# Forty embedding tables put into one DRAM tensor, with the field offsets added on the chip

## The chip, the cores and the metric

One Trainium2 chip, one of its cores. The metric is the device time of one execution in microseconds (us), the median of several runs; lower is better. The core's engines run their own instruction streams and meet through semaphores: TensorE (PE in the profile, its weight loads PEld), VectorE (DVE), ScalarE (ACT), GpSimd (POOL) and SyncE (SP). In this kernel SP issues the plain DMAs, and POOL issues the indirect DMAs that gather table rows by index.

## The reference

A recommendation model on a batch of 512. For each of 40 fields a row of 32 floats is fetched by id; every pair of fields (780 of them) is multiplied through its own 32 x 32 matrix; the pair values go through a dense layer to 16, a layer norm, and, with 16 context features, through three dense layers.

```python
e = stack([tbl_f[ids[:, f]] for f in range(40)], axis=1)     # 512 x 40 x 32
t = einsum('bpe,pef->bpf', e[:, idx_i, :], W)                # W: 780 x 32 x 32
p = einsum('bpf,bpf->bp', t, e[:, idx_j, :])
h = layer_norm(p @ dense_w + dense_b)                        # 512 x 16
x = concat([h, dense_ctx])                                   # 512 x 32
out = relu(relu(x @ W1 + b1) @ W2 + b2) @ W3                 # 512 x 1
```

The lines above are shortened. Six tables have 125,000 rows, the others 1,000 to 12,500; together they have 756,500 rows.

## The kernel before

The batch is worked on in two halves of 256, each as TH = 2 tiles of 128 samples. The 40 fields form G = 10 groups of R = 4, so there are 20 (half, group) steps g = 0 to 19, ten for each half. For each g, POOL issues eight indirect DMAs (L285), one for each tile and field: 128 rows of 128 bytes, fetched by the 128 ids in one column of `ids_sb`, into `emb`, a ring of RING = 6 groups. Each adds 16 to `gathered[g]`. POOL has nothing else to do: 160 gathers in the order of g, the first after a wait for `ids_in` (L275), and from g = 6 on a wait before each group that its ring place has been read (L280, L281). In that order each gather reads another table than the gather before it.

When a group has landed, PE turns it (`turn`, L501, into `x_ps[1]`), DVE splits it into a high and a low part (`split_group`, L427 and L431), and PE spreads the parts (`spread_parts`, L515); ACT copies the results to SBUF (L315, L306). PE waits for the gather in `turn`, DVE in `split_group`.

Before the main loop the pair matrices are prepared in 14 chunks (the W stage): SP loads a chunk into `early` (L251), DVE and ACT split it (L400, L407, L361), PE spreads it over the array (L594, L596), ACT and DVE copy it out (L366, L413). The first three groups are turned between the chunks.

The main loop then walks `ORDER`: for each half, for J = 0 to 9, for I = 0 to J, one step of matmuls (L617, the pair products of group I with group J), a multiply on DVE (L485) and, two steps later, the sum matmuls (L530). Group J has J + 1 steps, so early groups of a half give PE little work and late ones much. The top layers of the first half run between the steps of the second; those of the second half run at the end.

At the start SP issues the loads of `ids` (L245), of the identity (L246) and of the first chunks (L251). DVE begins with six memsets (L459 to L464), the last of which raises `memset_done`; ACT waits for it before its first activation (L345), and then copies the identity (L348, L351), on which PE's first matmul depends (`ident_kept`).

Of the kernel before, what the change touches and what calls it, by code (L numbers as in the profile page):

```python
# [18 lines left out]
B, F, E, D = 512, 40, 32, 16  # L19
# [3 lines left out]
P = 128  # L23
BT = B // P
# [12 lines left out]
RING = 6  # L37
# [1 line left out]
HIGH_BITS = 0xFFFFF000  # L39


def build(nc, ids, tables, w_nat, w_dense, dense_b, gamma, beta, ctx_in, w1, b1, w2, b2, w3,
          ident_in, sel_in, out):
    fp32, f32r, i32, u32 = mybir.dt.float32, mybir.dt.float32r, mybir.dt.int32, mybir.dt.uint32
    ALU, ACT, AX = mybir.AluOpType, mybir.ActivationFunctionType, mybir.AxisListType

    with ExitStack() as ctx:
        def sb(name, shape, dt=fp32):
            return ctx.enter_context(nc.sbuf_tensor(name, shape, dt))
# [4 lines left out]
        def sem(name):  # L54
            return ctx.enter_context(nc.semaphore(name))
# [7 lines left out]
        emb = sb("emb", [P, RING, TH, R, E])  # L63
        emb_high = sb("emb_high", [P, TH, R, E])
        emb_parts = sb("emb_parts", [P, TH, R, 2, E], f32r)
        wd_sb = sb("wd_sb", [P, NBR * R, D])
        prod = sb("prod", [P, PRODS, R, BH])
        ids_sb = sb("ids_sb", [P, F, BT], i32)
        ident_r = sb("ident_r", [P, P], f32r)

# [39 lines left out]
        top_ps = psum("top_ps", [P, BH])  # L110

        ids_in = sem("ids_in")
        gathered = [sem(f"gathered{g}") for g in range(HALVES * G)]
        w_in = [sem(f"w_in{i}") for i in range(RAW)]
        w_high_ready = sem("w_high_ready")
# [70 lines left out]
        def chunk_rows(c):  # L186
            return min(CR, NBR - c * CR)
# [55 lines left out]
        @block.sync  # L243
        def _(sp):
            sp.dma_start(ids_sb[:], ids).then_inc(ids_in, 16)  # L245
            sp.dma_start(ident_raw, ident_in).then_inc(ident_in_sb, 16)  # L246
            for c in range(NC):
                if c >= RAW:

                    sp.wait_ge(w_split, c - RAW + 1)  # L250
                sp.dma_start(w_raw[:, c % RAW, 0:chunk_rows(c) * P],  # L251
                             w_nat[:, c * CR * P:(c * CR + chunk_rows(c)) * P]).then_inc(w_in[c % RAW], 16)
            for j in range(R):
                sp.dma_start(wd_sb[j * E:(j + 1) * E].rearrange("p k d -> p (k d)"),
                             w_dense[j:j + 1, :].to_broadcast([E, NBR * R * D])).then_inc(consts_in, 16)

            sp.wait_ge(memset_done, 1)

            sp.wait_ge(w_split, NC)
            for dst, src in ((sel[:], sel_in), (db_sb[0:D], dense_b), (gcol[0:D], gamma),  # L260
                             (bcol[0:D], beta), (w1_sb[:], w1), (b1_sb[:], b1),
                             (w2_sb, w2.rearrange("(k p) n -> p k n", p=P)), (b2_sb[:], b2),
                             (w3_sb[:], w3),
                             (cat[:, :, D:], ctx_in.rearrange("(t p) c -> p t c", p=P))):
                sp.dma_start(dst, src).then_inc(top_in, 16)

            sp.wait_ge(y_kept, HALVES)
            sp.dma_start(out, y_sb.rearrange("p h b -> p (h b)")).then_inc(stored, 16)

            sp.wait_ge(stored, 16)  # L270

        @block.gpsimd
        def _(pool):

            pool.wait_ge(ids_in, 16)  # L275
            for g in range(NG):
                half, J = divmod(g, G)
                if g >= RING:

                    pool.wait_ge(x_split, g - RING + 1)  # L280
                    pool.wait_ge(turned, g - RING + 1)  # L281
                for t in range(TH):
                    for r in range(R):
                        f = J * R + r
                        pool.indirect_dma_start(  # L285
                            emb[:, g % RING, t, r, :], None, tables[f],
                            bass.IndirectOffsetOnAxis(ap=ids_sb[:, f, half * TH + t:half * TH + t + 1], axis=0),
                        ).then_inc(gathered[g], 16)

# [101 lines left out]
        def _(dve):  # L391
# [41 lines left out]
            def top(half, piece, c=0, k=0):  # L433
# [17 lines left out]
                if piece == "scale":  # L451
# [4 lines left out]
                    dve.tensor_tensor(cat[:, half * TH:(half + 1) * TH, 0:D], h_sb[:],  # L456
                                      rstd[:].unsqueeze(2).to_broadcast([P, TH, D]), ALU.mult).then_inc(cat_ready, 1)

            dve.memset(spread[:].bitcast(fp32), 0.0)  # L459
            dve.memset(hT_ps[:], 0.0)  # L460
            dve.memset(db_sb[:], 0.0)
# [10 lines left out]
            for s, (half, J, I) in enumerate(ORDER):  # L472
                g = half * G + J
# [205 lines left out]
```

## Time and profile before

| what | us |
|---|---|
| median of 3 runs | 237.98 (237.68 to 238.3) |
| span of the profiled execution, first to last instruction | 236.4 |
| what lies around the span, as median less span | 1.58 |
| POOL busy in the span (160 gathers) | 153.1 |
| PE busy | 205.9 |
| DVE busy | 172.0 |
| ACT busy | 98.4 |

The profiled execution has no timed figure of its own beside its span; its time is taken as the median. Busy time counts instructions, not the time between them that an engine's sequencer needs: the profile calls that idle time "issue" where nothing that it shows ended it. A row of the timeline reads: start, duration, engine, line, operation, result <- sources, count, and in brackets the idle time before it and what ended it. PEclk is the granted TensorE clock as a share of 2.4 GHz.

### The profile page before, as it was taken

The numbers are of one execution on the slowest core, as the hardware profiler recorded it, in microseconds if no ns is written. First come the engines' busy times: TensorE is split into PE (matmuls) and PEld (weight loads), VectorE is DVE, ScalarE is ACT, GpSimd is POOL, SyncE is SP. The second block draws the span as 40 slices with busy tenths as digits, with TensorE's granted clock in tenths as the row PEclk, the third lists the DMA queues.
The fourth block names the chain that finished last, engine by engine and source line by source line (L and its number), as shares of the span: only waits on it lengthen the run. The fifth ranks groups of instructions, "written<-read, shape, count | busy, mean of one in ns | idle before, by whom it ended". The sixth has DMA issues, their size and how long they took to land.

```text
span 236.4 us, 4062 instructions
## 1 busy us (share of the span) xinstructions
PE 205.9 (87%) x1560; PEld 123.2 (52%) x1560; DVE 172.0 (73%) x217; ACT 98.4 (42%) x194; POOL 153.3 (65%) x164
## 2 busy tenths in 40 slices
PE   0898696989698999999977599869979999999996
PEld 0666564754354545555545165454545565655463
DVE  4598494699767989999935257837859898989810
ACT  5669789744414314040265041513515140413052
POOL 4777777777777777777777777777777777400000
PEclk9999798899979999999975757967999999999999
DMA  5453369240010000000000000000000000000000
GB/s 177 130 141 106 103 136 215 45 107 15 15 14 14 13 17 14 11 18 14 17 11 14 14 14 14 14 14 14 15 14 14 15 15 12 14 0 3 0 0 0
DMA packets 9412, 9.07 MB, mean 38 GB/s; under 512 B 4113, under 2 KB 7569, under 8 KB 9266
## 3 DMA queue, kind: packets, MB, share of 16 engines
q1 hardware_dynamic: 4274, 6.19, 9.8%
q0 software_dynamic: 5120, 2.63, 6.6%
q8 instruction: 12, 0.20, 0.3%
q14 instruction: 6, 0.05, 0.1%
HBM read 8.81 MB, written 0.00 MB: 37 GB/s over the span
## 4 chain that ended last, share of the span: by engine, by line
POOL 55%; PE 23%; issue 18%; DMA 2%; DVE 1%; ACT 0%; POOLq 0%; DVEq 0%
POOL emb L285 55%; PE t_ps L617 8%; PE hT_ps L530 7%; PE x_ps L569 2%; PE top_ps L569 1%; DMA emb<-tbl,ids_sb 1%; PE x_ps L515 1%; PE t_ps L559 1%; DMA ids_sb<-ids 1%; DVE prod L485 1%; PE x_ps L501 1%; PE top_ps L559 1%; PE top_ps L577 0%; PE hT_ps L577 0%; PE top_ps L543 0%
## 5 line engine op out<-in xcount | busy, mean ns | idle before, releaser
L285 POOL DMA_INDIRECT emb<-tbl,ids_sb x160 | 153.1, 957 | 50.9 <-issue 48.5
L485 DVE TENSOR_TENSOR prod<-t_ps,xT 128x1024 f32<-128x1024 f32 (+1 forms) x110 | 128.2, 1174 | 27.7 <-PE t_ps L617 27.1
L617 PE MATMUL t_ps<-x_stack,w_stack 128*128 128x256 f32 x420 | 83.1, 322 | 1.2 <-ACT x_stack L306 0.9
L617 PEld LDWEIGHTS t_ps<-x_stack,w_stack 128*128 128x128 f32 x420 | 61.4, 204 | 33.9 <-issue 17.4
L530 PE MATMUL hT_ps<-prod,wd_sb 128*16 128x256 f32 x840 | 73.0, 406 | 0.1
L306 ACT ACTIVATE x_stack<-x_ps 64x512 fp32r<-64x512 f32 x80 | 47.3, 591 | 17.2 <-PE x_ps L515 15.7
L594 PE MATMUL t_ps<-x_stack,spread 128*128 128x512 f32 (+1 forms) x56 | 25.5, 456 | 12.4 <-ACT w_stack L366 6.5
L298 ACT ACTIVATE emb_parts<-emb_high 128x256 fp32r<-128x256 f32 x20 | 8.3, 416 | 49.0 <-DVE emb_high L427 49.0
L596 PE MATMUL t_ps<-x_stack,spread 128*128 128x512 f32 (+1 forms) x56 | 24.4, 436 | 0.0
L530 PEld LDWEIGHTS hT_ps<-prod,wd_sb 128*16 128x16 f32 x840 | 14.6, 96 | 16.5 <-issue 2.7
L594 PEld LDWEIGHTS t_ps<-x_stack,spread 128*128 128x128 f32 x56 | 12.2, 218 | 18.9 <-ACT x_stack L361 9.0
L413 DVE CAST w_stack<-t_ps 128x512 fp32r<-128x512 f32 (+1 forms) x21 | 13.7, 674 | 11.0 <-PE t_ps L596 10.7
L315 ACT ACTIVATE xT<-x_ps 128x256 f32<-128x256 f32 x20 | 7.7, 383 | 29.7 <-PE x_ps L501 29.6
L366 ACT ACTIVATE w_stack<-t_ps 128x512 fp32r<-128x512 f32 (+1 forms) x35 | 18.6, 587 | 1.1 <-PE t_ps L596 1.1
L515 PE MATMUL x_ps<-ident_r,emb_parts 128*128 128x128 f32 x80 | 14.3, 306 | 5.2 <-DVE emb_parts L431 3.0
L515 PEld LDWEIGHTS x_ps<-ident_r,emb_parts 128*128 128x128 f32 x80 | 11.7, 210 | 13.0 <-DVE emb_parts L431 8.5
L501 PE MATMUL x_ps<-ident_r,emb 128*128 128x128 f32 x40 | 9.5, 324 | 9.7 <-DMA emb<-tbl,ids_sb 9.7
L501 PEld LDWEIGHTS x_ps<-ident_r,emb 128*128 128x128 f32 x40 | 4.6, 153 | 17.9 <-DMA emb<-tbl,ids_sb 13.4
L596 PEld LDWEIGHTS t_ps<-x_stack,spread 128*128 128x128 f32 x56 | 12.3, 219 | 1.8
L427 DVE TENSOR_SCALAR emb_high<-emb 128x256 uint32<-128x256 uint32 x20 | 5.7, 286 | 9.0 <-DMA emb<-tbl,ids_sb 9.0
L361 ACT ACTIVATE x_stack<-early 128x512 fp32r<-128x512 f32 (+1 forms) x14 | 8.8, 626 | 8.3 <-DVE early L400 8.0
L407 DVE TENSOR_TENSOR x_stack<-early 128x512 fp32r<-128x512 f32 (+1 forms) x14 | 9.8, 697 | 0.5
(48 smaller groups left out, 58.6 us busy)
## 6 DMA issues: line engine op xcount, KB each, us to landing
early<-w_nat SPq DMA_DIRECT2D x13, 256.0 KB, 2.7
emb<-tbl,ids_sb POOLq DMA_INDIRECT x160, 2.3
wd_sb<-w_dense SPq DMA_DIRECT2D x4, 440.0 KB, 8.3
early<-w SPq DMA_DIRECT2D x1, 512.0 KB
early<-w_nat SPq DMA_DIRECT2D x1, 192.0 KB
ids_sb<-ids SPq DMA_DIRECT2D x1, 80.0 KB, 1.9
emb_high<-ident_in SPq DMA_DIRECT2D x1, 64.0 KB, 1.9
w_sb<-w SPq DMA_DIRECT2D x1, 64.0 KB
```

What stands on the lines that cost most here:

```text
L285: pool.indirect_dma_start(emb[:, g % RING, t, r, :], None, tables[f], bass.IndirectOffsetOnAxis(ap=ids_sb[:, f, half * TH + t:half * TH + ...
L306: act.activation(x_stack[place * 2 * E:(place + 1) * 2 * E, g % G, u::2, :], x_ps[0][u * 2 * E:(u + 1) * 2 * E], ACT.Copy).then_inc(x_kept, 1)
L366: act.activation(dst, src, ACT.Copy).then_inc(w_kept["act"], 1)
L407: dve.tensor_tensor(w_low_r[:, c % 2, cols], w_raw[:, c % RAW, cols], w_high[:, c % 2, cols], ALU.subtract).then_inc(w_split, 1)
L413: dve.tensor_copy(dst, src).then_inc(w_kept["dve"], 1)
L485: dve.tensor_tensor(prod[:, s % PRODS, 0:n, :], t_ps[s % 2][:, 0:n, :], xT[:, g % XT:g % XT + 1, :].to_broadcast([P, n, BH]), ALU.mult).th ...
L501: last = pe.transpose(x_ps[1][:, 0, t * P:(t + 1) * P], emb[:, g % RING, t].rearrange("p r e -> p (r e)"), ident)
L515: last = pe.matmul(x_ps[0][:, r // 2, t * P:(t + 1) * P], emb_parts[:, t, r:r + 2].rearrange("p r s e -> p (r s e)"), ident_r[:], start=Tr ...
L530: last = pe.matmul(hT_ps[q * E:q * E + D, half, :], wd_sb[:, row * R + q, :], prod[:, s % PRODS, q, :], start=row == (0 if q < R - 1 else ...
L594: pe.matmul(w_bank(q)[:, cols], spread[:, 4 * q + 2:4 * q + 6, :].rearrange("p s e -> p (s e)"), w_high_r[:, c % 2, cols], start=True, sto ...
L596: pe.matmul(w_bank(q)[:, cols], spread[:, 4 * q:4 * q + 4, :].rearrange("p s e -> p (s e)"), w_low_r[:, c % 2, cols], start=False, stop=Tr ...
L617: last = pe.matmul(t_ps[s % 2][:, q, :], w_stack[:, q, row, :], x_stack[:, I, q, :], start=True, stop=True)
```

## The change

The 40 tables are joined into one DRAM tensor `table` of 756,500 rows before the launch, and all 160 gathers name it as their source. Ids stay relative to their field as they come in; a second small input, `base_in`, holds for every partition, field and tile the first row of that field in `table` (int32, 128 x 160, as large as the ids). SP loads it behind the ids into a view of `prod` (a buffer of the main loop that is unused until then), DVE adds it to `ids_sb` in place, and POOL's first gather waits for that add (`rows_ready`) where it waited for the ids. The add is DVE's first instruction; the memsets stand behind it.

```diff
+        base_sb = prod[:, 0].rearrange("p q b -> p (q b)")[:, 0:F * BT].bitcast(i32).rearrange("p (f t) -> p f t", t=BT)
...
             sp.dma_start(ids_sb[:], ids).then_inc(ids_in, 16)
+            sp.dma_start(base_sb, base_in).then_inc(base_in_sb, 16)
             sp.dma_start(ident_raw, ident_in).then_inc(ident_in_sb, 16)
...
-            pool.wait_ge(ids_in, 16)
+            pool.wait_ge(rows_ready, 1)
             for g in range(NG):
...
                         pool.indirect_dma_start(
-                            emb[:, g % RING, t, r, :], None, tables[f],
+                            emb[:, g % RING, t, r, :], None, table,
                             bass.IndirectOffsetOnAxis(ap=ids_sb[:, f, half * TH + t:half * TH + t + 1], axis=0),
                         ).then_inc(gathered[g], 16)
...
+
+            dve.wait_ge(ids_in, 16)
+            dve.wait_ge(base_in_sb, 16)
+            dve.tensor_tensor(ids_sb[:], ids_sb[:], base_sb, ALU.add).then_inc(rows_ready, 1)
             dve.memset(spread[:].bitcast(fp32), 0.0)
...
-    for f in range(F):
-        arrays[f"tbl_{f}"] = a[f"tbl_{f}"]
+    arrays["table"] = np.concatenate([a[f"tbl_{f}"] for f in range(F)], axis=0)
+    first = np.cumsum([0] + [a[f"tbl_{f}"].shape[0] for f in range(F - 1)]).astype(np.int32)
+    arrays["base_in"] = np.ascontiguousarray(np.broadcast_to(first[None, :, None], (P, F, BT)))
```

POOL's stream at the start, before the change (`tbl_0` to `tbl_5` are the tables of fields 0 to 5):

```order
L285 DMA emb<-tbl_0,ids_sb 128x32 [waits ids_in]
L285 DMA emb<-tbl_1,ids_sb 128x32
L285 DMA emb<-tbl_2,ids_sb 128x32
L285 DMA emb<-tbl_3,ids_sb 128x32
L285 DMA emb<-tbl_0,ids_sb 128x32
L285 DMA emb<-tbl_1,ids_sb 128x32
L285 DMA emb<-tbl_2,ids_sb 128x32
L285 DMA emb<-tbl_3,ids_sb 128x32
L285 DMA emb<-tbl_4,ids_sb 128x32
L285 DMA emb<-tbl_5,ids_sb 128x32
```

The same place in the changed kernel (equal rows are drawn together):

```order
L289 DMA emb<-table,ids_sb 128x32 [waits rows_ready]
L289 DMA emb<-table,ids_sb 128x32 x47
L289 DMA emb<-table,ids_sb 128x32 [waits turned,x_split]
L289 DMA emb<-table,ids_sb 128x32 x7
L289 DMA emb<-table,ids_sb 128x32 [waits turned,x_split]
```

The number and order of the gathers and the waits for ring places are as before; the source and the first wait are others, and no instruction stands between two gathers in either.

DVE's stream at the start, before the change, up to the first chunk of the W stage:

```order
L459 MEMSET spread 128x576
L460 MEMSET hT_ps 128x512
L461 MEMSET db_sb 128x1
L462 MEMSET gcol 32x1
L463 MEMSET bcol 32x1
L464 MEMSET eps 128x1
L400 TENSOR_SCALAR early<-early 128x512 [waits w_in0]
L407 TENSOR_TENSOR x_stack<-early 128x512 [waits w_high_ready]
```

The same place in the changed kernel:

```order
L466 ISA ids_sb<-ids_sb,prod 128x320 [waits base_in_sb,ids_in]
L467 MEMSET spread 128x576
L468 MEMSET hT_ps 128x512
L469 MEMSET db_sb 128x1
L470 MEMSET gcol 32x1
L471 MEMSET bcol 32x1
L472 MEMSET eps 128x1
L404 TENSOR_SCALAR early<-early 128x512 [waits w_in0]
L411 TENSOR_TENSOR x_stack<-early 128x512 [waits w_high_ready]
```

The int32 add is built as one instruction over 320 halves of 16 bits a partition, and the six memsets, which waited for nothing, now stand behind its two waits.

SP's stream at the start, before the change:

```order
L245 DMA ids_sb<-ids 128x160
L246 DMA emb_high<-ident_in 128x128
L251 DMA early<-w_nat 128x512 x4
L251 DMA early<-w_nat 128x512 [waits w_split] x9
L251 DMA early<-w_nat 128x384 [waits w_split]
```

And in the changed kernel:

```order
L248 DMA ids_sb<-ids 128x160
L249 DMA prod<-base_in 128x160
L250 DMA emb_high<-ident_in 128x128
L255 DMA early<-w_nat 128x512 x4
L255 DMA early<-w_nat 128x512 [waits w_split] x9
L255 DMA early<-w_nat 128x384 [waits w_split]
```

The new load takes the place of the identity's, and everything behind it on SP moves by one issue.

## Rows read from the trace of the kernel before

**Rows 1.** The page: the span, POOL in 40 slices, the group of the gathers.

```profile
span 236.4 us, 4062 instructions
...
POOL 4777777777777777777777777777777777400000
...
L285 POOL DMA_INDIRECT emb<-tbl,ids_sb x160 | 153.1, 957 | 50.9 <-issue 48.5
```

**Rows 2.** The gathers by source line: durations (ns); who waited (us, times).

```profile
L285 POOL DMA_INDIRECT emb<-tbl,ids_sb x160: 940/944/1185, 2.9 to 203.5; - x160
...
  PEld x_ps L501: 13.4, 8
  PE x_ps L501: 9.7, 6
```

**Rows 3.** The timeline of POOL: first gathers, one long gather.

```profile
2.93 1.08 POOL L285 DMA_INDIRECT emb<-tbl,ids_sb  x1 [2.48 <-DMA ids_sb<-ids]
...
5.56 0.94 POOL L285 DMA_INDIRECT emb<-tbl,ids_sb  x1 [0.30 <-issue]
...
117.63 1.18 POOL L285 DMA_INDIRECT emb<-tbl,ids_sb  x1 [0.30 <-issue]
```

**Rows 4.** The chain that ended last: start, us, what; its beginning and around 169 to 175.

```profile
0.74 1.92 DMA ids_sb<-ids
2.66 0.27 issue
...
169.17 0.27 issue
...
173.19 2.37 DMA emb<-tbl,ids_sb
...
175.60 0.44 PE x_ps L501 x2
```

**Rows 5.** The timeline of PE: `turn` of groups 5 and 17.

```profile
65.00 0.44 PE L501 MATMUL x_ps<-ident_r,emb 128*128 128x128 f32 x2 [1.80 <-DMA emb<-tbl,ids_sb]
...
185.92 0.44 PE L501 MATMUL x_ps<-ident_r,emb 128*128 128x128 f32 x2
```

**Rows 6.** One stretch: PE, PEld, DVE, ACT, POOL busy, PEclk, DMA share, GB/s.

```profile
180.00:190.00 10.00, 10.00 (x95) 5.32 (x95) 8.94 (x10) 3.18 (x7) 7.56 (x9) 1.00 0.09 14
```

**Rows 7.** The timeline of all engines over the first 7 us.

```profile
0.74 1.28 ACT L345 ACT_TABLE_LOAD   x1 [0.74 <-PEq L672]
...
0.93 0.54 DVE L459 MEMSET spread<- 128x576 f32 x1 [0.93 <-PEq L672]
1.19 0.41 SPq L246 DMA_DIRECT2D emb_high<-ident_in  x1
...
2.12 0.06 DVE L464 MEMSET eps<- 128x1 f32 x1
2.21 0.20 ACT L345 ACTIVATE std<-eps 128x1 f32<-128x1 f32 x1 [0.18 <-DVE eps L464]
...
3.07 0.31 ACT L348 ACTIVATE ident_r<-emb_high 128x128 fp32r<-128x128 f32 x1 [0.66 <-DMA emb_high<-ident_in]
3.29 1.07 ACT L351 ACTIVATE spread<-emb_high 32x64 fp32r<-32x64 f32 x4
...
4.98 0.63 ACT L361 ACTIVATE x_stack<-early 128x512 fp32r<-128x512 f32 x1 [0.62 <-DVE early L400]
...
5.58 0.43 DVE L400 TENSOR_SCALAR early<-early 128x512 uint32<-128x512 uint32 x1
...
5.81 0.76 PE L594 MATMUL t_ps<-x_stack,spread 128*128 128x512 f32 x1 [5.81 <-DVE x_stack L407]
```

**Rows 8.** DVE's two-input instructions by line (ns) and one in the timeline.

```profile
L448 DVE TENSOR_TENSOR sq<-h_sb x2: 193/193/193, 144.4 to 225.2; 128x32 f32<-128x32 f32 x2
...
L431 DVE TENSOR_TENSOR emb_parts<-emb,emb_high x20: 424/426/457, 19.3 to 215.5; 128x256 fp32r<-128x256 f32 x20
...
117.57 0.43 DVE L431 TENSOR_TENSOR emb_parts<-emb,emb_high 128x256 fp32r<-128x256 f32 x1
```

More of the change, by code:

```diff
@@ L39, with build @@
 HIGH_BITS = 0xFFFFF000
-def build(nc, ids, tables, w_nat, w_dense, dense_b, gamma, beta, ctx_in, w1, b1, w2, b2, w3,
+def build(nc, ids, base_in, table, w_nat, w_dense, dense_b, gamma, beta, ctx_in, w1, b1, w2, b2, w3,
           ident_in, sel_in, out):
@@ L112, in build @@
         ids_in = sem("ids_in")
+        base_in_sb = sem("base_in_sb")
+        rows_ready = sem("rows_ready")
         gathered = [sem(f"gathered{g}") for g in range(HALVES * G)]
@@ L674 @@
     out = nc.dram_tensor("out", (B, 1), mybir.dt.float32, kind="ExternalOutput").ap()
-    tables = [ap.pop(f"tbl_{f}") for f in range(F)]
-    build(nc, tables=tables, out=out.rearrange("b o -> o b"), **ap)
+    build(nc, out=out.rearrange("b o -> o b"), **ap)
     r = run_bass_kernel_spmd(nc, [arrays], core_ids=[0])
```

## The prediction

> **What bounds the kernel now.** I read the page first, then the gathers by their source line, then the chain that ended last, and last the timelines of the engines that meet the gathers. POOL is busy at the same share, seven tenths, in nearly every slice until 204 us [rows 1]. That is no engine with time to spare: by source line, 160 gathers run from 2.9 to 203.5 us, each 944 ns in the median [rows 2], and all the idle time between them, 48.5 us, ends with nothing but "issue" [rows 1]. So a gather takes 0.94 us and its dispatch 0.30 us, one about every 1.25 us [rows 3], and no wait for a ring place ever holds POOL up. From its first gather on POOL's stream is rigid: whatever moves that gather moves all.
>
> Does the end hang on this stream? The chain says so up to one point: it begins with the load of the ids, goes through POOL's gathers, and leaves them at the one of 173.19, whose rows land 2.37 us later and release `turn` at 175.60 [rows 4]. This is the last gather of g = 16 (135 gathers before it). From there on the chain is PE work: `turn` of g = 17 at 185.92 has no wait in its row [rows 5], and PE is busy all of the stretch around it, at a granted clock of 1.00, that is 2.4 GHz [rows 6]. So a delay of POOL's first gather passes in full to the end; a faster pace of the gathers would pass until PE had no more waits. What PE waited for gathers is 13.4 us at its weight loads and 9.7 us at its matmuls [rows 2]; a weight load and its matmul stand behind the same landing, so these overlap, and I take 13.4 us as all that PE could win back.
>
> **The change part by part.** *The gathers.* Neither their number, their rows, their bytes nor what stands between them changes. No row shows two gathers in succession from one table, so the trace does not show the price of the switch. Its upper bound is the whole dispatch of 0.30 us, its lower bound nothing. I take nothing: the dispatch before the first gather, which follows no table, is 0.27 us (from 2.66 to 2.93), and after a wait for a ring place it is 0.27 us too [rows 4]. The source as a table of 756,500 rows should not matter for the duration: tables of 1,000 and of 125,000 rows share the minimum and median of 940 and 944 ns [rows 2].
>
> *The start of the gathers.* Before: the ids' load begins at 0.74, takes 1.92 us, and POOL begins at 2.93 after 0.27 us of dispatch [rows 4]. After: the base is SP's second load, in the slot in which the identity's began, 1.19 [rows 7]. It has the bytes of the ids, so I give it their 1.92 us: it lands at 3.11. (The identity, begun at 1.19, let ACT begin at 3.07 [rows 7], so this is near.) DVE begins 0.04 us later, as PE did behind the landing at 175.56 (173.19 + 2.37), at 3.15. The add has no row. Two-input instructions of DVE take 193 ns for 32 elements a partition and 426 for 256 [rows 8], that is 0.16 us and 1.04 ns for each element. The add has 160 words or 320 halves: 0.33 or 0.49 us. Which of the two the engine counts no row tells; I take 0.33, since an int32 word has the bytes of the float that these rows count, and keep 0.49 as a bound. The add ends at 3.48; a semaphore between engines costs 0.03 us (DVE's memset ends at 2.18, ACT begins at 2.21 [rows 7]); with 0.27 us of dispatch POOL's first gather begins at 3.78 instead of 2.93: **0.85 us later**. With halves it is 1.01. The lower end, with an add as short as 193 ns, is 0.71. For the upper end I let the add take 0.49 and lengthen one gather from 0.94 to 1.18, the worst of the 160 but for 5 ns [rows 2, 3]: 1.25.
>
> That last bound has a reason. The long gather of 117.63 ran beside DVE's L431 of 117.57, which has two SBUF inputs [rows 3, 8]; one at 5.56 beside L400 of 5.58, with one input, took 0.94 [rows 3, 7]. In the new order the memsets run under the first gather; they have no input, so I add nothing for them in the sum. The Trainium skill, SBUF — State Buffer, section "Who interferes with whom", says that a VectorE instruction with two SBUF inputs contends with a GpSimd instruction that reads SBUF. The rows agree, with 1.18 against 0.94. By that rule the add itself could hold up a gather, but here it ends before the first one begins, so the sum by the rule is 0.85 us again, and 1.09 if the memsets did what L431 does.
>
> *DVE's memsets and what waits behind them.* They ran from 0.93 to 2.18, covered by the wait for the first chunk. They now wait for ids and base and run from 3.48 to 4.73. ACT's first activation waits for the last of them, and ACT's identity copies stand behind it in its order: the copies began at 3.07 and ended at 4.36 (3.29 + 1.07), and now begin near 4.98 and end near 6.27. ACT's first chunk copy then begins at 6.27, not 4.98, and PE's first matmul near 6.93, not 5.81: 1.1 us later [rows 7]. SP's chunk loads move by only 0.45 us. What hides this is PE's wait for g = 5: `turn` at 65.00 stood 1.80 us behind a landing that itself moves by 0.85 [rows 5], so PE still waits there some 1.80 - 1.1 + 0.85 = 1.5 us. Without that cover it would cost 1.1 in place of 0.85 us, not both.
>
> *The sum.* +0.85 us on a span of 236.4 [rows 1] gives 237.25; with the 1.58 us around it, the median of 237.98 becomes **238.8**. A difference of about 0.3%, 0.71 us here, is what a measurement of this kernel can tell from no change. The forecast is not far above that.
>
> **The rivals.**
> *The switch of the table costs.* If part of each dispatch, or of the 0.94 us, is a lookup made when the source changes, one source removes it. For it: the dispatch stands before all 160 gathers, and each of them but the first follows another table. Against it: the 0.27 us at the start and after ring waits, where a lookup of another table changed nothing, and the evenness, since tables used a second time four gathers later pay the same 0.30. The price: 135 gathers precede the deciding one, so 6.3 ns a gather pay for the delay (0.85 / 135), and at 12 ns the kernel is faster by more than 0.3%. If the whole 0.27 us went, POOL would be 36 us earlier at that gather, more than PE's waits; the gain would end at their 13.4 us, a time near 224.6.
>
> *Too small to be seen.* The add is near its lower end, or long gathers fall more luckily: all 160 together lie 153.1 - 160 x 0.944 = 2.1 us over the median [rows 1, 2], and a shifted DVE can move some tenths of that either way. The time would be near 238.4.
>
> *The W stage ends late and matters.* If ACT and PE keep 1.1 to 1.3 us of delay past g = 5, the time is 239.1 to 239.3. Against it stands the wait of 1.80 us there.
>
> *The add brings a load of its program.* The built program shows it as no ordinary add. ACT's table load took 1.28 us [rows 7]; as much in front of the add would give 238.83 + 1.28 = 240.1. No load instruction stands in DVE's new rows.
>
> **How the numbers follow.** The sum as worked out, 0.53 (238.7 to 239.3 by its own bounds); too small to be seen, 0.25; the switch costs, 0.12, of which 0.11 are faster by more than 0.3%; the W stage, 0.06; the program's load, 0.04. Slower is 0.53 + 0.06 + 0.04 = 0.63, the same 0.25 + 0.01 = 0.26, faster 0.11. The range leaves out the gain by the switch below and the program's load above, 0.16 together, and runs from the lowest of "too small" to above the W stage: 238.0 to 239.6.
>
> **What would show it.** Right: POOL's first gather at 3.7 to 4.0, the 160 at 944 ns in the median with 0.30 us between, the last near 204.4; `turn` of g = 16 still waiting, near 176.4. PE's first matmul near 6.9, with PE's wait at g = 5 still there. Wrong: idle time at "issue" far from 48.5 us, or a median far from 944 ns, in either direction; a first gather past 4.5; or a chain that no longer leaves POOL at g = 16.

## The result, and the profile after

The changed kernel takes 239.23 us (median of 4 runs, 239.05 to 239.39) against 237.86 us for the kernel before in the same measurement (237.68 to 238.3): a ratio of 1.0056, with a 95% interval of 1.0042 to 1.007. By the ratio it is slower by 1.33 us (1.0 to 1.7; the two medians differ by 1.37), where 0.85 us were forecast. 239.23 lies in the range; the direction is the likeliest one of the three; the size is half as large again.

The page of the changed kernel, with the lines that answer to [rows 1]:

```profile
span 237.6 us, 4065 instructions
...
POOL 2777777777777777777777777777777777500000
...
L289 POOL DMA_INDIRECT emb<-table,ids_sb x160 | 153.0, 956 | 52.3 <-issue 48.5
```

The gathers by their source line, as in [rows 2]:

```profile
L289 POOL DMA_INDIRECT emb<-table,ids_sb x160: 940/944/1159, 4.3 to 204.8; - x160
...
  issue: 48.5, 159
  DVE ids_sb L466: 3.9, 1
...
  PEld x_ps L509: 16.1, 8
  PE x_ps L509: 12.4, 6
```

The reader is to see two things. The pace did not move: minimum and median are 940 and 944 ns as before, the sum is 153.0 us where it was 153.1, and the dispatch between gathers is 48.5 us in both. What moved is the start: POOL's first gather begins at 4.3 instead of 2.9 us, behind the add.

The chain that ended last, at its beginning, shows what that start is made of (compare [rows 4]; a row is start, us, what):

```profile
0.74 0.39 SPq L248
...
1.19 2.38 DMA prod<-base_in
3.57 0.03 issue
3.60 0.02 DVEq L465
3.62 0.09 issue
3.71 0.34 DVE ids_sb L466
4.04 0.27 issue
4.32 1.08 POOL emb L289
```

The load of the offsets is issued at 1.19, as expected, but takes 2.38 us. DVE then needs 0.14 us to start (0.03, 0.02 and 0.09), the add takes 0.33, and POOL's dispatch 0.27. Before, the same gather began at 2.93: it is 1.39 us late here, not 0.85.

From its timeline, the first memset and the first matmul, `turn` of g = 5, 15, 16 and 17, and between them the last gather of g = 16:

```profile
4.10 0.54 DVE L467 MEMSET spread<- 128x576 f32 x1
...
7.52 0.77 PE L602 MATMUL t_ps<-x_stack,spread 128*128 128x512 f32 x1 [7.52 <-ACT x_stack L365]
...
66.52 0.44 PE L509 MATMUL x_ps<-ident_r,emb 128*128 128x128 f32 x2 [2.37 <-DMA emb<-table,ids_sb]
...
166.66 0.44 PE L509 MATMUL x_ps<-ident_r,emb 128*128 128x128 f32 x2 [1.20 <-DMA emb<-table,ids_sb]
...
174.32 0.95 POOL L289 DMA_INDIRECT emb<-table,ids_sb  x1 [0.30 <-issue]
...
176.65 0.44 PE L509 MATMUL x_ps<-ident_r,emb 128*128 128x128 f32 x2
...
186.97 0.44 PE L509 MATMUL x_ps<-ident_r,emb 128*128 128x128 f32 x2
```

That last gather stood at 173.19 [rows 4] and now stands at 174.32, 1.13 us later: of the 1.39 us, 0.26 were won back on the way, where fewer or shorter long gathers stood. `turn` of g = 16 moved from 175.60 to 176.65, that of g = 17 from 185.92 [rows 5] to 186.97, both by 1.05 us, and the span grew from 236.4 to 237.6. (What lies around the span is 1.75 to 1.86 us in every later execution for which both are known, and not the 1.58 of the table of before; that moves the level of a forecast and not its difference.)

### The profile page after: what moved, and what is told of

Same layout as the page of the kernel before. It is cut to its first block, busy times and chain, and to the rows that moved or that the text cites. A ratio compares the mean times of both kernels' runs of the same rounds, so it can differ in the third digit from the quotient of the medians.

```text
span 237.6 us, 4065 instructions
## 1 busy us (share of the span) xinstructions
PE 203.3 (86%) x1560; PEld 121.9 (51%) x1560; DVE 172.6 (73%) x218; ACT 98.2 (41%) x194; POOL 153.2 (64%) x164
## 4 chain that ended last, share of the span: by engine, by line
POOL 51%; PE 27%; issue 17%; DMA 2%; DVE 2%; ACT 0%; SPq 0%; POOLq 0%; DVEq 0%
POOL emb L289 51%; PE t_ps L625 10%; PE hT_ps L538 9%; PE x_ps L577 2%; PE x_ps L523 1%; PE top_ps L577 1%; DMA prod<-base_in 1%; DMA emb<-table,ids_sb 1%; PE t_ps L567 1%; PE x_ps L509 1%; PE top_ps L567 1%; DVE prod L493 1%; PE top_ps L585 0%; PE hT_ps L585 0%; PE top_ps L551 0%
## 5 line engine op out<-in xcount | busy, mean ns | idle before, releaser
L289 POOL DMA_INDIRECT emb<-table,ids_sb x160 | 153.0, 956 | 52.3 <-issue 48.5
L625 PE MATMUL t_ps<-x_stack,w_stack 128*128 128x256 f32 x420 | 82.2, 319 | 1.2 <-ACT x_stack L310 0.9
L625 PEld LDWEIGHTS t_ps<-x_stack,w_stack 128*128 128x128 f32 x420 | 60.7, 201 | 33.4 <-issue 16.8
L538 PE MATMUL hT_ps<-prod,wd_sb 128*16 128x256 f32 x840 | 72.2, 403 | 0.1
L431 DVE TENSOR_SCALAR emb_high<-emb 128x256 uint32<-128x256 uint32 x20 | 6.2, 311 | 11.7 <-DMA emb<-table,ids_sb 11.7
```

Of the source, the lines that this page charges most:

```text
L289: pool.indirect_dma_start(emb[:, g % RING, t, r, :], None, table, bass.IndirectOffsetOnAxis(ap=ids_sb[:, f, half * TH + t:half * TH + t + ...
L538: last = pe.matmul(hT_ps[q * E:q * E + D, half, :], wd_sb[:, row * R + q, :], prod[:, s % PRODS, q, :], start=row == (0 if q < R - 1 else ...
L625: last = pe.matmul(t_ps[s % 2][:, q, :], w_stack[:, q, row, :], x_stack[:, I, q, :], start=True, stop=True)
```

## The experiments

Eight kernels were run, in two groups, each beside the kernel before on the same chip. The median of before was 238.50 us in the first group (a to c, f) and 238.66 us in the second (d, e, g, h), above the 237.86 of the first measurement, so ratios are compared and not times; a ratio is turned into microseconds on 238 us. The theory to be tested: the cost of the change is the later start of POOL's first gather, passed to the end in full; the source itself costs and gains nothing.

**a. One source, no offsets.** It leaves out the offsets and the add, so its gathers fetch other rows than the reference asks for.

```diff
-            sp.dma_start(base_sb, base_in).then_inc(base_in_sb, 16)
...
-            pool.wait_ge(rows_ready, 1)
+            pool.wait_ge(ids_in, 16)
...
-            dve.wait_ge(ids_in, 16)
-            dve.wait_ge(base_in_sb, 16)
-            dve.tensor_tensor(ids_sb[:], ids_sb[:], base_sb, ALU.add).then_inc(rows_ready, 1)
```

> One table as the source of all gathers, but neither the load of the offsets nor the add: the ids stay relative to their field, so every gather reads from the first field's part of the joined table, and the rows are not those of the reference. POOL waits for the ids alone, as before the change. Theory (the whole cost is the later start, the source costs nothing): first gather at 2.93 us as before, 160 gathers of 944 ns with 48.5 us of dispatch, time within 0.3% of the 237.9 before. Rival 1 (a switch of the source costs): dispatch below 48.5 us and a time under 237.2. Rival 2 (the joined table makes the gathers dearer): longer gathers, or later landings than 2.3 us, and up to the 239.2 of the change.

Measured: 238.53 us, a ratio of 0.9999 (0.9979 to 1.002). The page's group of the gathers:

```profile
L288 POOL DMA_INDIRECT emb<-table,ids_sb x160 | 153.2, 958 | 50.9 <-issue 48.4
```

The first gather began at 2.87. With one source for all gathers, dispatch and durations are those of 40 sources (940 ns at least, 944 in the median): the switch of the table costs nothing that shows, and the interval of the time leaves 0.5 us to either side, 3 ns a gather. The prediction's rival of the switch had needed 6.3 ns for each gather, which over 160 gathers is 1.0 us; the dispatch moved by 0.1 us and the busy time by 0.1 the other way. The rows that it fetches lie in the first 125,000 of the joined table (five tables have that many rows, not six), so what the whole table costs is judged by the changed kernel itself, whose median landing is the same 2.3 us, and by f.

**b. The later start alone, with 40 tables.** The offsets are zeros, and the gathers keep their 40 sources.

```diff
             sp.dma_start(ids_sb[:], ids).then_inc(ids_in, 16)
+            sp.dma_start(base_sb, base_in).then_inc(base_in_sb, 16)
...
-            pool.wait_ge(ids_in, 16)
+            pool.wait_ge(rows_ready, 1)
...
+            dve.wait_ge(ids_in, 16)
+            dve.wait_ge(base_in_sb, 16)
+            dve.tensor_tensor(ids_sb[:], ids_sb[:], base_sb, ALU.add).then_inc(rows_ready, 1)
...
+    arrays["base_in"] = np.zeros((P, F, BT), np.int32)
```

> The 40 tables of before, with the second load and the add put in, the offsets being zeros. Theory: the later start alone makes the time, so POOL's first gather is near 4.32 and the time 239.2 (between 238.9 and 239.5). Rival 1 (the joined table takes part of the loss back, since the pace gains): above 239.5. Rival 2 (the joined table makes the gathers dearer): clearly under 239.2, down to 237.9.

Measured: 239.39 us, a ratio of 1.0041 (1.0023 to 1.0059), 0.98 us on a kernel of 238. The beginning of its chain:

```profile
1.19 1.95 DMA prod<-base_in
3.13 0.03 issue
3.16 0.02 DVEq L464
3.18 0.09 issue
3.27 0.34 DVE ids_sb L465
3.61 0.27 issue
3.88 1.08 POOL emb L289
```

A loss comes without the joined table, so the source is not needed for it. It is smaller than the change's 1.33, as if the joined table cost the rest, but the two intervals overlap, and f, which reads the whole joined table, loses nothing. The first gather is not at 4.32 but at 3.88, since the same load landed after 1.95 us here and not after 2.38. So the load's time varies between executions, and the 2.38 of the changed kernel's profile is the longest that any profile shows.

**c. Offsets first, ids second.**

```diff
+            sp.dma_start(base_sb, base_in).then_inc(base_in_sb, 16)
             sp.dma_start(ids_sb[:], ids).then_inc(ids_in, 16)
-            sp.dma_start(base_sb, base_in).then_inc(base_in_sb, 16)
```

> The change with its first two loads exchanged, offsets first and ids second. It tells why the load of the offsets took 2.38 us where 1.92 was expected. Theory (the second of two loads of this size lands late, because it shares the queue with the first): the offsets land 1.9 us after 0.74, the ids 2.4 us after 1.19, the first gather stays at 4.3 and the time at 239.2. Rival (the load of the offsets is slow by itself): offsets at 3.1, ids at 3.1, first gather near 3.85 and the time near 238.8.

Measured: 239.33 us, a ratio of 1.0038 (1.002 to 1.0055). The view of its DMA issues (KB, median us to landing):

```profile
prod<-base_in SPq DMA_DIRECT2D x1, 80.0 KB, 1.8
ids_sb<-ids SPq DMA_DIRECT2D x1, 80.0 KB, 2.3
```

Its chain:

```profile
1.19 2.30 DMA ids_sb<-ids
3.49 0.02 issue
3.52 0.34 DVE ids_sb L466
3.85 0.27 issue
4.12 1.08 POOL emb L289
```

The offsets, now first, land after 1.8 us and the ids, now second, after 2.3: in this execution the late one goes with the place and not with the data, and the first gather stood at 4.12. The rival that this load is slow by itself falls: first, it is as fast as the ids were. But the theory's number, always 2.4 for the second, falls too: over the changed kernel and b, d, f, g and h the second load took 2.4, 1.9, 2.1, 2.0, 2.1 and 1.9 us, and the first, over all ten profiles but that of e, 1.8 to 2.0. The second load of this size takes 1.9 to 2.4 us; what decides within that was not settled, and that the two share the queue was not tested by itself. The chain shows one thing more: DVE begins 0.02 us after the landing and not 0.14. In the changed kernel's chain a row of DVE's queue (DVEq L465, the wait for the offsets) stands between the landing and the add; here, where the ids come last, none does. So the wait for the offsets is an instruction of its own, and the add itself carries the wait for the ids. That is read from the rows; the page of e, with one wait and one load, counts two instructions fewer than that of the change (4063 against 4065), which fits it.

**d. Memsets ahead of the add.**

```diff
-            dve.wait_ge(ids_in, 16)
-            dve.wait_ge(base_in_sb, 16)
-            dve.tensor_tensor(ids_sb[:], ids_sb[:], base_sb, ALU.add).then_inc(rows_ready, 1)
             dve.memset(spread[:].bitcast(fp32), 0.0)
...
             dve.memset(eps[:], LN_EPS).then_inc(memset_done, 1)
+            dve.wait_ge(ids_in, 16)
+            dve.wait_ge(base_in_sb, 16)
+            dve.tensor_tensor(ids_sb[:], ids_sb[:], base_sb, ALU.add).then_inc(rows_ready, 1)
```

> The change with DVE's six memsets ahead of the add, where nothing holds them up. Theory (the late preparation of the matrices is hidden behind PE's wait for the gathers): memsets at 0.93 as before the change, PE's first matmul near 6.3 instead of 7.52, the first gather still at 4.3, and the time unchanged at 239.2 (within 0.3). Rival (the late preparation carries part of the loss): 238.4 to 238.8.

Measured: 240.15 us (6 runs), a ratio of 1.0064 (1.0043 to 1.0084). From its timeline:

```profile
0.93 0.54 DVE L464 MEMSET spread<- 128x576 f32 x1 [0.93 <-PEq L681]
3.47 0.33 DVE L472 CUSTOM_DVE_ANT_0 ids_sb<-ids_sb,prod 128x320 uint16<-128x320 uint16 x1 [1.29 <-DMA prod<-base_in]
4.08 1.08 POOL L289 DMA_INDIRECT emb<-table,ids_sb  x1 [3.63 <-DVE ids_sb L472]
...
6.34 0.77 PE L602 MATMUL t_ps<-x_stack,spread 128*128 128x512 f32 x1 [6.34 <-DVE x_stack L411]
```

PE's first matmul came 1.18 us earlier than in the changed kernel (6.34 against 7.52), and no time was won; the ratio is as high as that of the change. The late preparation of the matrices is hidden, as was said of it. The first gather takes 1.08 us here, where the memsets were over at 2.2, and 1.08 in the changed kernel, where they ran beside it: they don't lengthen it. (Why the first gather takes 1.08 and not 0.94, in every kernel, stays open.) That agrees with the Trainium skill, SBUF — State Buffer, "Who interferes with whom": a VectorE instruction with at most one SBUF input, outside its two-port modes, leaves GpSimd alone. That a memset runs outside those modes no row here shows.

**e. One load for both.** The halves lie side by side in one input; the add writes the sum to `ids_sb`.

```diff
-            sp.dma_start(ids_sb[:], ids).then_inc(ids_in, 16)
-            sp.dma_start(base_sb, base_in).then_inc(base_in_sb, 16)
+            sp.dma_start(both_sb, ids_and_base).then_inc(ids_in, 16)
...
-            dve.wait_ge(base_in_sb, 16)
-            dve.tensor_tensor(ids_sb[:], ids_sb[:], base_sb, ALU.add).then_inc(rows_ready, 1)
+            dve.tensor_tensor(ids_sb[:], both_sb[:, 0], both_sb[:, 1], ALU.add).then_inc(rows_ready, 1)
```

> The change with ids and offsets side by side in one input of 160 KB and one load, the add writing the sum. Theory (the second load costs its later issue, 0.45 us, and the sharing of the queue): the one load is issued at 0.74 and lands near 3.1, the add runs 0.33 us, the first gather is near 3.9, and the time 238.8, some 0.4 under the change. Rival (the bytes cost it, not the second issue): landing near 3.6, first gather at 4.3, time 239.2.

Measured: 239.12 us, a ratio of 1.0023 (1.0011 to 1.0034), 0.55 us. Its chain:

```profile
0.74 2.30 DMA prod<-ids_and_base
3.04 0.02 issue
3.07 0.34 DVE ids_sb L464
3.40 0.27 issue
3.68 1.08 POOL emb L288
```

160 KB in one load land at 3.04, as early as the second of the two loads in its best execution (1.19 + 1.85 in h) and 0.53 us before that of the changed kernel; DVE, with the one wait in the add, begins 0.02 us later. The rival, that the bytes cost the time and not the second issue, had asked for a landing near 3.6 and falls. It is the cheapest form tried of an add that stands in front of every gather: its interval ends at 1.0034, that of the change begins at 1.0042 (b and c lie between, and their intervals overlap with that of e).

**f. The gathers of field 0 first.** Field 0 begins at row 0 of the joined table, so its ids need no offset.

```diff
-            pool.wait_ge(rows_ready, 1)
+            pool.wait_ge(ids_in, 16)
...
-                for t in range(TH):
-                    for r in range(R):
-                        f = J * R + r
...
+                order = [(t, r) for t in range(TH) for r in range(R)]
+                if g == 0:
+                    order.sort(key=lambda x: x[1] > 0)
+                for t, r in order:
+                    f = J * R + r
+                    if g == 0 and (t, r) == (0, 1):
+                        pool.wait_ge(rows_ready, 1)
...
-            dve.tensor_tensor(ids_sb[:], ids_sb[:], base_sb, ALU.add).then_inc(rows_ready, 1)
+            dve.tensor_tensor(ids_sb[:, 1:], ids_sb[:, 1:], base_sb[:, 1:], ALU.add).then_inc(rows_ready, 1)
```

> The change, with the two gathers of field 0 put first in group 0; its first row is 0, so its ids need no add, these two wait for the ids alone, and the add leaves field 0 out. Theory: the two gathers (2.5 us of POOL) cover the add, the first gather is at 2.93 again, POOL's last is near 203.5, and the time returns to that of before, 237.9 (within 0.3%), although DVE, ACT and PE start the preparation of the matrices as late as in the change (first matmul near 7.5). Rival (the late start of the matrices costs its part): between 238.4 and 239.2 with POOL at 2.93.

Measured: 238.23 us, a ratio of 0.999 (0.9966 to 1.0015, some 0.6 us to either side): no difference from before that shows. From its timeline:

```profile
2.96 1.08 POOL L293 DMA_INDIRECT emb<-table,ids_sb  x1 [2.52 <-DMA ids_sb<-ids]
3.36 0.32 DVE L470 CUSTOM_DVE_ANT_0 ids_sb<-ids_sb,prod 128x312 uint16<-128x312 uint16 x1 [3.36 <-DMA prod<-base_in]
4.35 0.94 POOL L293 DMA_INDIRECT emb<-table,ids_sb  x1 [0.30 <-issue]
5.59 0.95 POOL L293 DMA_INDIRECT emb<-table,ids_sb  x1 [0.30 <-issue]
...
7.16 0.77 PE L606 MATMUL t_ps<-x_stack,spread 128*128 128x512 f32 x1 [7.16 <-ACT x_stack L369]
```

The add runs under the first gather, the third gather (the first that needs the sum) follows at the usual 0.30 us, and the loss is gone, although PE's first matmul is as late as 7.16. This is the whole change with its cost hidden.

**g. Both: field 0 first and memsets ahead.** The edits of d and f together.

> The two gathers of field 0 first, and DVE's memsets ahead of the add. Theory: POOL at 2.93, first matmul near 6.3, time that of before, 237.9 within 0.3%, and no gain over the version with the late memsets, since the preparation is not on the path. Rival: clearly faster than that version by 0.3 or more.

Measured: 238.53 us, a ratio of 0.9997 (0.9978 to 1.0016). First gather at 3.02, first matmul at 6.53, nothing won over f, as the theory said.

**h. A longer start.**

```diff
             dve.wait_ge(base_in_sb, 16)
+            dve.memset(prod[:, 1], 0.0)
+            dve.memset(prod[:, 2], 0.0)
             dve.tensor_tensor(ids_sb[:], ids_sb[:], base_sb, ALU.add).then_inc(rows_ready, 1)
```

> The change with two more DVE memsets of 1024 elements a partition, of a buffer that is not yet used, between the waits and the add: some 1.9 us more in front of the first gather. Theory (a delay of the first gather passes in full to the end): first gather near 6.2, time near 241.1. Rival (part of it is taken up by waits further on): less than 240.5.

Measured: 241.86 us (4 runs), a ratio of 1.0125 (1.0108 to 1.0142), 2.98 us (by the two medians 3.20). The first gather in its timeline:

```profile
5.83 1.08 POOL L289 DMA_INDIRECT emb<-table,ids_sb  x1 [5.38 <-DVE ids_sb L468]
```

The first gather is 2.90 us later than the 2.93 of before, and the time 2.98 us longer. (The 5.83 is below the 6.2 expected, mainly since the load took 1.85 us in this execution and not 2.38.) Nothing further on takes up any of it.

All nine kernels together, in the order of the first gather's delay against 2.93. The next two columns are read from the same execution: by how much the last gather of g = 16 is later than the 173.19 of before, and by how much the span is longer than 236.4. The last is the median over 4 to 12 executions, as the ratio less one, times 238.

| kernel | first gather, us | its delay, us | last of g = 16 later, us | span longer, us | time added, us |
|---|---|---|---|---|---|
| a | 2.87 | -0.06 | 0.02 | 0.1 | -0.0 |
| f | 2.96 | 0.03 | 0.20 | 0.3 | -0.2 |
| g | 3.02 | 0.09 | 0.91 | 0.9 | -0.1 |
| e | 3.68 | 0.75 | 0.57 | 0.6 | 0.5 |
| b | 3.88 | 0.95 | 1.69 | 1.6 | 1.0 |
| d | 4.08 | 1.15 | 1.16 | 1.1 | 1.5 |
| c | 4.12 | 1.19 | 1.11 | 1.3 | 0.9 |
| the change | 4.32 | 1.39 | 1.13 | 1.2 | 1.3 |
| h | 5.83 | 2.90 | 3.73 | 3.7 | 3.0 |

Two things are to be seen. From the last gather of g = 16 to the end the delay passes one for one, within 0.2 us, in each of the nine executions. Ahead of that gather the stretch is not equally long in all executions: from the first gather to the last of g = 16 it takes 170.26 us before, and from 170.00 (the change) to 171.09 (h) in the others, as the mean gather takes 955 to 962 ns. So a single execution can add up to 0.8 us to the delay on the way, as g and h do, or take 0.3 us off it, and a row's first delay and its time are not to be compared more closely than that. Within the intervals of the times, some 0.3 to 0.6 us to either side, the time added is the first gather's delay in every row.

## Why the prediction was right, and what was mis-sized

**The bound.** Right: POOL's stream is rigid, and a shift of its first gather reaches the end in full. Run h shows it for 2.9 us, the spans of all nine executions follow POOL's last gather of g = 16, and f shows that nothing else in the change costs beyond its 0.6 us of interval, since with POOL's start restored the loss is gone.

**The gathers' price.** Right, and here shown and not only argued: taking nothing for the switch of the table was the step on which the sign hung. The 0.27 us of dispatch on which the prediction leaned could not show it, since the first gather too has a source that might have to be looked up. Run a has one source and the pace of before, run b has 40 sources and a loss all the same. The rival "the switch of the table costs" falls.

**The start of the gathers.** Right in its parts, short in size: 0.85 was forecast, 1.33 measured. Two terms of the sum were too small. The load of the offsets was given the ids' 1.92 us; as the second load it took 1.9 to 2.4, and 2.38 in the changed kernel's profile, 0.46 more. DVE was given 0.04 us from the landing to its start; it took 0.14, where the wait that ended last stood in an instruction ahead of the add (so in b and d), and 0.02 in c and e, where by the reading above the add itself carried it. The add was right, 0.33 forecast and 0.33 measured: counting words gave its duration, though no run shows how the engine counts; the semaphore and the dispatch, 0.30 forecast, were 0.27. 0.46 + 0.10 - 0.03 = 0.53 is the 0.54 by which the first gather missed 3.78. The bounds of the sum reached to 1.25 through a longer add and a longer gather; the load's own time, which turned out to be the term that varies, had been given no bound at all. So 1.33 lies a little past the sum's own upper bound (its interval, 1.0 to 1.7, reaches across it), and that bound stood there for a longer add and a longer gather, neither of which came. That the time lies in the stated range is therefore owed in part to luck. Nor is the near equality of 1.39 at the first gather and 1.33 in the time exact: in the profiled execution 1.13 of the 1.39 was left at the last gather of g = 16.

**The longer gather behind the upper bound.** Its reading was incomplete. The gather of 5.56 that took 0.94 us did not run beside one-input work alone: from 6.05 on DVE ran L407, which subtracts one part of `early` in SBUF from another.

```profile
5.58 0.43 DVE L400 TENSOR_SCALAR early<-early 128x512 uint32<-128x512 uint32 x1
6.05 0.69 DVE L407 TENSOR_TENSOR x_stack<-early 128x512 fp32r<-128x512 f32 x1
```

In the changed kernel, too, the gather of 5.70 took 0.94 us beside the same subtraction (5.74 to 6.43). So a two-input instruction beside a gather does not always lengthen it; what does in general is taken up in the last section. The 0.24 us of this bound were not needed: 12 of the 160 gathers take over 1.0 us before the change, and 12 after it.

**The memsets and the W stage.** Right: PE's first matmul moved to 7.52 (6.93 was forecast, with the add ending 0.56 us earlier), PE still waited at g = 5, for 2.37 us, and d and g, which undo this delay, win nothing. The rival "the W stage ends late and matters" falls.

**The add brings a load of its program.** Nothing stands in front of the add but its waits, and it takes 0.33 us, though it runs once in each execution. This rival falls too.

**Where the chain leaves POOL.** Not as said: `turn` of g = 16 was to wait still, and the chain leaves POOL at the last gather of g = 15, whose `turn` at 166.66 waits 1.20 us; PE reaches g = 16 at 176.65 without a wait. This is one of the signs that the prediction had named for being wrong. But it was a close thing: the gather of g = 16 at 174.32 would land at 176.69 with the 2.37 us of before and at 176.6 with the median of 2.3, so PE came there as the rows landed, and the eight gathers of g = 16 take as long (9.99 us from 164.33) as PE's work between the two turns (9.99 from 166.66). In all eight experiments the chain leaves POOL at g = 16 again. The other signs: the last gather came at 204.79 (204.4 forecast), the first at 4.32, past the 4.0 of "right" and short of the 4.5 of "wrong".

**Too small to be seen.** This rival falls: the interval of the loss begins at 1.0 us, beyond the 0.71 that it allowed. Only e, one load, comes below that.

## What to carry to other kernels

When one engine's stream runs without a gap from its first instruction to near the end, ask of any change only two things: does its pace move, and does its first instruction move; the second costs one for one, however small it looks. A preparation that all later work waits for can often be hidden by doing first the piece that doesn't need it, as here the two gathers of the field whose offset is zero. And a load that is queued behind another of the same size should get a range of times in a forecast, not the time of the first.

## What the runs showed of the hardware that was not expected

The second of two loads of 80 KB on one queue, issued 0.45 us after the first, took 1.9 to 2.4 us over seven executions, the first 1.8 to 2.0; one load of 160 KB took 2.30. DVE's add began 0.14 us after a landing for which an instruction ahead of it had waited (the change, b, d), and 0.02 us after one for which it waited itself (c, e). An indirect DMA's cost on GpSimd did not depend on the source: 944 ns in the median and 0.30 us of dispatch, for 40 source tensors of 1,000 to 125,000 rows and for one of 756,500. In d, g and h the median was 947 ns; what sets that no run shows.

And the long gathers have a place. Counted in the timelines of all ten profiles, gathers over 1.0 us are 63 of the 72 that begin while DVE runs only the split's subtraction (L431 before the change: 128x256, both inputs in SBUF), and none of the 874 that begin while it runs only the main loop's multiply (L485), which also has two inputs, one of them in PSUM. Of the 72 that begin beside the W stage's subtraction (L407) 25 are long. No run changed DVE's part to test this.
